# A two-layer graph network: state rows turned by VectorE blocks and DMA instead of TensorE transposes

**Profile.** One profiled execution on the slowest core, in us unless ns is written; L12 is line 12 of the kernel. 1 busy time (PEld: TensorE's weight loads), 2 busy tenths in 40 slices (PEclk: granted clock), 3 DMA queues, 4 the chain that ended last, 5 costly groups with the idle time before them and its releaser, 6 DMA issues.

```text
span 1539.3 us, 21488 instructions
## 1 busy us (share of the span) xinstructions
PE 1486.1 (97%) x7925; PEld 1258.3 (82%) x7925; DVE 951.3 (62%) x2000; ACT 766.5 (50%) x1319; POOL 42.3 (3%) x49
## 2 busy tenths in 40 slices
PE   5899999999899999999999999999999999999996
PEld 4899999999778888888788888878888888888884
DVE  4698777779365666565566655566556557434457
ACT  3899988999434333334334443334433343433332
POOL 0000000000000000000000000000000000000001
PEclk8999999999999999999999999999999999999998
DMA  5002111113220100121001011110100011000002
GB/s 205 29 15 70 55 55 42 55 55 110 97 83 0 56 1 1 55 83 61 24 0 56 0 56 60 51 56 0 55 1 28 0 55 56 0 0 1 0 5 78
DMA packets 35166, 65.74 MB, mean 43 GB/s; under 512 B 2816, under 2 KB 28160, under 8 KB 32128
## 3 DMA queue, kind: packets, MB, share of 16 engines
q1 hardware_dynamic: 35072, 64.50, 12.2%
HBM read 40.38 MB, written 24.12 MB: 42 GB/s over the span
## 4 chain that ended last, share of the span: by engine, by line
PE 92%; DVE 5%; issue 1%; ACT 1%; DMA 1%; SPq 0%; DVEq 0%; ACTq 0%
PE upper L968 26%; PE lower L939 24%; PE lower L968 16%; PE upper L323 10%; PE upper L284 4%; PE lower L296 3%; PE lower L962 3%; PE lower L304 2%; PE upper L265 1%; PE upper L952 1%; PE upper L950 1%; DVE logits L536 1%; DVE logits L530 1%; DMA x_in<-in_x_dram 1%; DVE cand L1285 0%
## 5 line engine op out<-in xcount | busy, mean ns | idle before, releaser
L939 PE MATMUL lower<-adjT_hi,state_hi 128*128 128x512 f32 x768 | 307.4, 400 | 11.2 <-issue 11.2
L939 PE MATMUL lower<-adjT_hi,state_lo 128*128 128x512 f32 x768 | 306.2, 399 | 0.0
L939 PEld LDWEIGHTS lower<-adjT_hi,state_hi 128*128 128x128 f32 x768 | 146.2, 190 | 47.8 <-issue 12.3
L1086 ACT ACTIVATE aT_hi<-lower 128x512 fp32r<-128x512 f32 x96 | 57.4, 598 | 255.3 <-PE lower L939 255.3
L939 PEld LDWEIGHTS lower<-adjT_hi,state_lo 128*128 128x128 f32 x768 | 146.2, 190 | 34.9
L1209 DVE TENSOR_TENSOR aT_lo<-lower,aT_hi 128x512 fp32r<-128x512 f32 x96 | 65.3, 689 | 150.2 <-ACT aT_hi L1086 150.2
L1269 DVE SCALAR_TENSOR_TENSOR reset<-reset,adj_rows 128x512 f32<-128x512 f32 x96 | 66.4, 692 | 143.5 <-ACT reset L1131 143.5
L968 PE MATMUL upper<-aT_hi,gate_lo 128*128 128x512 f32 x384 | 152.0, 396 | 0.0
L968 PE MATMUL upper<-aT_lo,gate_hi 128*128 128x512 f32 x384 | 151.8, 395 | 0.0
L968 PE MATMUL upper<-aT_hi,gate_hi 128*128 128x512 f32 x384 | 151.8, 395 | 0.0
L1150 ACT ACTIVATE cand<-lower,bias 128x512 f32<-128x512 f32 x96 | 66.1, 688 | 138.1 <-DVE adj_rows L1288 103.9
(11 more groups left out here) (149 smaller groups left out, 3373.8 us busy)
## 6 DMA issues: line engine op xcount, KB each, us to landing
x_rows<-in_x_dram SPq DMA_DIRECT2D x8, 1024.0 KB, 8.5
adj_rows<-x_rows SPq DMA_DIRECT2D x8, 1024.0 KB, 4.8
x_in<-in_x_dram SPq DMA_DIRECT2D x7, 1024.0 KB, 6.4
mixed_rows<-mixed SPq DMA_DIRECT2D x14, 512.0 KB, 3.3
out_dram<-adj_rows SPq DMA_DIRECT2D x7, 1024.0 KB, 4.5
adj_rows<-in_adj_dram SPq DMA_DIRECT2D x8, 512.0 KB, 9.8
late_rows<-mixed_rows SPq DMA_DIRECT2D x4, 1024.0 KB, 4.9
x_rows<-late_rows SPq DMA_DIRECT2D x4, 1024.0 KB, 4.9
```

What stands on the lines that cost most here:

```text
L939: last = nc.tensor.matmul(lower[q][:, :], w, m, start=(i == 0), stop=(i == len(prods) - 1))
```

**Timings so far.**

| what | us |
|---|---|
| median of 3 runs (1539.16 to 1541.54) | 1540.1 |
| the profiled execution | 1541.33 |
| span of its profile | 1539.3 |
| PE busy in the span | 1486.1 (97%) |
| DVE busy | 951.3 (62%) |
| ACT busy | 766.5 (50%) |
| chain that ended last, by PE | 92% |
| chain, PE L939 (neighbour sums) | 24% |
| chain, PE L968 (gates) | 26% in `upper` and 16% in `lower` |
| chain, PE L962 (`turn_back`) | 3% |
| chain, PE L950 and L952 (`turn_first`) | 1% each |
| DMA, share of 16 engines | 12.2% |

**Task.**

```python
# x: [8, 1024, 256], adj: [1024, 1024] of zeros and ones, D = 256
x = layernorm(x + attention(x, W, a, beta, adj))      # layer 0, a masked softmax over nodes
h = x                                                 # layer 1, three steps
for _ in range(3):
    a_in = a_out = einsum('nm,bmd->bnd', adj, h)
    av = concatenate([a_in, a_out], axis=-1)
    z = sigmoid(av @ w3.T + b3 + h @ u3.T + bu3)
    r = sigmoid(av @ w4.T + b4 + h @ u3.T + bu3)
    hv = tanh(av @ w5.T + b5 + (r * h) @ u5.T + bu5)
    h = (1 - z) * h + z * hv
out = layernorm(x + h)
```

**Patch.** The 16 `turn_back` transposes of each turn and all `turn_first` matmuls but those of the first batch leave PE. A 128x128 transpose is put together from two parts: DVE transposes each 32x32 block in place (`nc.vector.transpose`), and 16 DMAs from SBUF to SBUF, 64 KB each, move the blocks between the four groups of 32 partitions. This is done in both directions: `turn_state` and `bring_back` make rows of a new state, `turn_rows` and `set_state` make the transposed state of a new batch. To let the DMAs move long lines, the nodes of the transposed tensors are renumbered (group of 32, then tile, then node), in the adjacency too, and the rows are kept in blocks of 32 features. One rows tile and one tile for the turned blocks remain where there were two rows tiles; the layer-0 rows of coming batches are therefore worked on in windows of two tiles, saved to DRAM, and loaded as a whole at a border turn (`load_rows`). The residual goes through the tile of turned blocks. The very last turn back stays on PE. Left out below are declarations, the adjacency's renumbering, and the last turn and tail.

```diff
--- before.py
+++ after.py
+def blocks(ap):
+    return ap.rearrange("p (k a) -> p k a", a=SUB)
+def tile_blocks(ap):
+    return ap.rearrange("p t (k a) -> p k t a", a=SUB)
+def by_rows(ap):
+    return ap.rearrange("p (j t b) -> p j t b", j=ROWS, t=NT)
...
-    last_result = hT[0].rearrange("p a (t f) -> p (a t) f", f=FEAT)
-    rows, x_rows, elu = [shared.state_rows, shared.late_rows], shared.x_rows, shared.elu
+    last_rows = hT[0].rearrange("p a n -> p (a n)").rearrange("p (k t a) -> p k t a", k=BLOCKS, t=NT)
+    rows, turned, elu = shared.state_rows, shared.late_rows, shared.elu
+    unit_m = [shared.x_rows[:, 2 * w:2 * w + 2, :] for w in range(2)]
+    unit_x = [shared.x_rows[:, 4 + 2 * w:6 + 2 * w, :] for w in range(2)]
+    unit_rows = [u.rearrange("p t f -> p (t f)").rearrange("p (k t a) -> p k t a", k=BLOCKS, t=2) for u in unit_x]
+    last_state = turned[:, :, :, :].rearrange("p (k j) t a -> p k (j t a)", k=KC)
+    turned_state = turned[:, :, :, :].rearrange("p (k j) t a -> p k (j t a)", k=KC)
...
+        def load_unit(b, q):
+            w = q % 2
+            known(unit(b, q) - 1, 16 * (window_use(b, q) - 1))
+            sp.wait_ge(x1_ready, unit(b, q) - 1)
+            sp.dma_start(unit_m[w], mixed_in[b, :, quarter(q), :]).then_inc(unit_loaded[w], 16)
+            sp.wait_ge(x1_saved[w], 16 * (window_use(b, q) - 1))
+            sp.dma_start(unit_x[w], x_tiles[b][:, quarter(q), :]).then_inc(unit_loaded[w], 16)
...
+        def save_unit(b, q):
+            sp.wait_ge(x1_ready, unit(b, q) + 1)
+            sp.dma_start(x1[b, :, :, quarter(q), :], unit_rows[q % 2]).then_inc(x1_saved[q % 2], 16)
+        def bring_back(n):
+            known(4 * n + 4, 4 * n - 2, 4 * n)
+            sp.wait_ge(h_lo_ready, 4 * n + 4)
+            for j in range(ROWS):
+                if j % 2 == 0:
+                    sp.wait_ge(state_turned, 4 * n - 4 + j + 2)
+                for i in range(ROWS):
+                    src = turned[SUB * i:SUB * (i + 1), :, :, :].rearrange("p (k j) t a -> p k j (t a)", k=KC)[:, :, j, :]
+                    dst = rows[SUB * j:SUB * (j + 1), :, :, :].rearrange("p (k i) t a -> p k i (t a)", k=KC)[:, :, i, :]
+                    sp.dma_start(dst, src).then_inc(back_loaded, 16)
+        def load_residual(n, b):
+            known(256 * n, 32 * b)
+            sp.wait_ge(back_loaded, 256 * n)
             if not (isinstance(b, int) and b == 0):
-                sp.wait_ge(stored, 16 * b)
-                sp.wait_ge(x1_saved, 16 * b)
-            sp.dma_start(result[:, :, :], x1[b]).then_inc(residual_loaded, 16)
+                saved(b)
+            sp.dma_start(turned[:, :, :, :], x1[b]).then_inc(residual_loaded, 16)
...
+        def load_rows(b):
+            known(QUARTERS * (b - 1), 32 * b)
+            if isinstance(b, int) and b == 1:
+                sp.wait_ge(h_lo_ready, 4)
+            else:
+                sp.wait_ge(y_ready, QUARTERS * (b - 1))
+            saved(b)
+            sp.dma_start(rows[:, :, :, :], x1[b]).then_inc(rows_loaded, 16)
...
+        def set_state(s, b):
+            sp.wait_ge(rows_turned, KC * b)
+            for j in range(ROWS):
+                for i in range(ROWS):
+                    src = turned[SUB * j:SUB * (j + 1), :, :, :].rearrange("p (k i) t b -> p k i (t b)", k=KC)[:, :, i, :]
+                    sp.dma_start(hT[s][SUB * i:SUB * (i + 1), :, j * FEAT:(j + 1) * FEAT], src).then_inc(hT_loaded, 16)
...
+        def turn(pair, j, following=True):
+            n = TURNS * pair + j
+            first = isinstance(n, int) and n == 0
+            b, ahead = finished(pair, j), next_batch(pair, j)
+            last_pair = isinstance(pair, int) and pair == PAIRS - 1
+            if not first:
+                bring_back(n)
+                if b is not None:
+                    load_residual(n, b)
+                    if not (last_pair and j):
+                        load_rows(ahead)
+                        set_state((j + 1) % 2, ahead)
+            units = units_of(pair, j)
+            for at in range(0, len(units), 2):
+                for b_, q in units[at:at + 2]:
+                    save_unit(b_, q)
+                if first and at == 0:
+                    for b_, q in units[2:]:
+                        load_unit(b_, q)
+            if first:
+                load_rows(1)
+            if following:
+                coming = units_of(pair, j + 1) if j < TURNS - 2 else units_of(pair + 1, 1) if j == TURNS - 2 else []
+                for b_, q in coming:
+                    load_unit(b_, q)
+            if first:
+                set_state(1, 1)
+            elif b is not None:
+                store(b)
...
-            def turn_first(n, pair, s):
+            def turn_first():
                 for q, (c, k) in enumerate(PIECES):
-                    if not (isinstance(n, int) and n == 0):
-                        pe.wait_ge(r_ready, 4 * n - 4 + q + 1)
...
-            def turn_back(n, s, q):
+            def turn_back(q):
                 for t in range(2):
                     for k in range(KC):
-                        col = (2 * q + t) * P
                         last = nc.tensor.transpose(lower[q][:, t * FEAT + k * P:t * FEAT + (k + 1) * P],
-                                                   hT[s][:, k, col:col + P], ident[:, :])
+                                                   last_state[:, k, (2 * q + t) * P:(2 * q + t + 1) * P], ident[:, :])
                 last.then_inc(turned_back, 1)
...
                 neighbours(n, pair, step, 0)
-                if step == 0:
-                    if first:
-                        pe.wait_ge(shared.mixed_ready, NT * BATCHES)
-                        pe.wait_ge(shared.turned_hi, shared.uses)
-                    turn_first(n, pair, s)
+                if first:
+                    pe.wait_ge(shared.mixed_ready, NT * BATCHES)
+                    turn_first()
                 neighbours(n, pair, step, 1)
-                back = None
-                if not first:
-                    pe.wait_ge(hT_ready, 4 * n)
-                    back = (y_ready, 8 * pair - 4 if j == 0 else 8 * pair) if j in (0, TURNS - 1) else (h_lo_ready, 4 * n + 4)
-                def back_half(c):
-                    if not first:
-                        pe.wait_ge(aT_lo_ready, 4 * n + 2 * c + 2)
-                        for q in (2 * c, 2 * c + 1):
-                            turn_back(n, 1 - s, q)
-                back_half(0)
                 update(n, pair, step, s, 0)
-                back_half(1)
                 update(n, pair, step, s, 1)
                 reset_gate(n, 0)
-                candidate_neighbours(n, back, 0)
+                candidate_neighbours(0)
                 reset_gate(n, 1)
                 candidate_reset(n, 0)
-                candidate_neighbours(n, back, 1)
+                candidate_neighbours(1)
                 candidate_reset(n, 1)
...
+        def state_hi(n):
+            act.wait_ge(adj_done, 4 * n + 4)
+            act.wait_ge(back_loaded, 256 * n)
             for q in range(4):
-                act.wait_ge(turned_back, 4 * n - 4 + q + 1)
-                nc.scalar.activation(h_hi[:, 2 * q:2 * q + 2, :], lower[q][:, :].rearrange("p (t f) -> p t f", t=2),
-                                     ACT.Copy).then_inc(h_hi_ready, 1)
-        def rows_hi(pair, j):
-            s = int(j == 0)
-            act.wait_ge(adj_done, 4 * (TURNS * pair + j) + 4)
-            act.wait_ge(x1_ready, QUARTERS * (2 * pair + (1 if j == 0 else 2)))
+                nc.scalar.activation(tile_blocks(h_hi[:, quarter(q), :]), rows[:, :, quarter(q), :], ACT.Copy).then_inc(h_hi_ready, 1)
...
+        def rows_hi(n, b):
+            act.wait_ge(adj_done, 4 * n + 4)
+            act.wait_ge(rows_loaded, 16 * (b + 1))
...
             neighbours_hi(n, 1)
+            if inner:
+                state_hi(n)
+            update(n, 0)
+            if inner:
+                act.wait_ge(hT_ready, 4 * n)
+                next_state_hi(n, s, 0)
+            elif not last and not first:
+                rows_hi(n, next_batch(pair, j))
+            update(n, 1)
             exp_unit(2)
-            if j not in (0, TURNS - 1):
-                state_hi(pair, j)
-            elif not last and not first:
-                rows_hi(pair, j)
-            update(n, 0)
             exp_unit(3)
-            if j not in (0, TURNS - 1):
-                next_state_hi(n, j, 0)
-            update(n, 1)
             reset_gate(n, 0)
             reset_parts(n, 0)
             reset_gate(n, 1)
             candidate(n, 0)
             reset_parts(n, 1)
             if first:
-                rows_hi(pair, j)
+                rows_hi(n, 1)
             candidate(n, 1)
-            if j not in (0, TURNS - 1):
-                next_state_hi(n, j, 1)
+            if inner:
+                next_state_hi(n, s, 1)
...
+        def turn_rows(b):
+            dve.wait_ge(rows_loaded, 16 * (b + 1))
+            for k in range(KC):
```

(209 more changed lines are left out.)

123 lines of the change are left out of this document (48 added, 75 removed).

**Estimate beforehand.** PE was taken to bound the gated layer, so work removed from it counts fully unless the replacement makes PE wait: 1540 - 65 + 36 + 10 = 1521 us; predicted 1520 us, range 1483 to 1560.

**Outcome.** The kernel now needs 1.7% more time.

The changed kernel takes 1566.3 us (median of 4 runs, 1565.1 to 1567.8); the kernel before took 1540.5 us (median of 4). The ratio is 1.0168, 95% interval 1.0156 to 1.0181: 1.7% slower.

The account below looks back on a forecast made before the run.

Parts of the forecast that it names:

- What the change takes off TensorE: PE, gated layer: 1.74 us of back transposes in each of 23 turns, 40 us; new-batch matmuls 3.5 us seven times; together 65 us.
- No wait in the inner turns: Inner turns: block transposes end 8 us into the next turn, copies land at 13 to 15, rows read only after 15 us.
- The first border turns: Serial chain ahead of ACT's second z gate, wanted about 32 us into the turn, just fits; 2 us lost to DVE's row transposes.
- The block transposes on DVE: Inner turns: four block transposes on DVE, about 0.7 us each if they run like other 128x512 operations.
- The second border turn: Queue first waits for the preceding result's store, so the chain starts about 6 us later: 7 us waiting, 3 us lower clock.
- The turn behind it: Turn following the second border turn: the prediction gave no loss for it.
- The first two turns: First turn gains a save (2.4 us or more) and a load (4.9) before its new rows: 10 us.
- The end: Last turn and tail: the prediction had no term for them.
- the three border pairs: Three pairs of first and second border turns, with 2 us, 7 us and 3 us lost per pair: 36 us added.
- The strongest way to the other side: 16 small copies take 20 us instead of 6, rows 5 us late in some 20 turns: 1590 us; slower overall given 0.26.

**Why the prediction was wrong.**

The prediction was 1520 us, in the range 1483 to 1560, with slower given 0.26; measured were 1566.3 us.

**The main cause.** The changed kernel is slower because, in three turns of 24, a serial chain on one DMA queue makes TensorE wait some 12 us each, and what is late there is passed on to the next turn. These are turns 6, 12 and 18 of 0 to 23, the second of the two border turns in which a batch ends and another begins; with the turns behind them they lose 76.5 us over the 43.0 us of an undisturbed turn, more than the 65 us that the change takes off TensorE. The chain is: store of the last result, 16 copies of 64 KB, residual load, sum, load of the next batch's rows, their high part, z gate. Two things made it too long. Each copy takes the queue 0.64 us whatever it carries, and directly behind the store some take 1.0 to 1.4 us, so that 16 of them hold it for 11.8 us there. And the store ahead of them waits for a result that DVE scales only at the end of its work, 16 us into the turn. This is shown: with only the store moved behind the copies, with the same transfers and all of the computation, the kernel took 1524.0 us, 0.9905 of the kernel before; with the store left ahead and 12 of 16 copies left out it took 1499.7 us. With a quarter of the bytes in the same 16 copies it still took 1561.3 us, with half of the lines 1560.3 us (one run each).

**What the change takes off TensorE: right.** 65 us were forecast, from 1.74 us of back transposes in 23 turns and 3.5 us for a new batch, seven times. The 15 undisturbed turns went from 44.77 to 43.02 us, 1.75 us each.

**No wait in the inner turns: right, but with two errors that cancel.** Forecast was that DVE's block transposes end 8 us into a turn and that the copies then take 5 us and some latency, so that they land 13 to 15 us in. In turn 5, a first border turn, which begins at 646.1 us, the transposes ended at 654.1, and the last of the 16 copies landed at 660.6, 14.6 us in. The queue shows how:

```profile
648.74 10.44 SPq L905 DMA_DIRECT2D state_rows<-late_rows  x16
```

The first eight copies went while DVE still computed the second half of the state, so that only eight of the 16 had to be paid for behind the transposes. The price forecast for 16 was about that of eight. The first border turns were forecast to lose 2 us each; they lost nothing. The block transposes on DVE were also as forecast, about 0.7 us for 128x512 (from the groups of the changed kernel):

```profile
L1347 DVE STREAM_TRANSPOSE late_rows<-adj_rows 128x512 f32<-128x512 f32 x84 | 54.8, 690 | 27.7 <-DMA adj_rows<-late_rows 25.4
...
L1340 DVE STREAM_TRANSPOSE late_rows<-state_rows 128x1024 f32<-128x1024 f32 x12 | 14.2, 1220 | 0.0
```

**The second border turn: the mechanism right, the size wrong. This is the step that failed.** The prediction saw that the store ahead of the copies delays the chain, and started the copies about 6 us after the usual 8 us, 14 us into the turn. It then gave the 16 copies 6 us, worked out from the time in which 1 MB lands as one transfer (4.9 us), so that they would land 20 us in. They started 16.6 us in, took 11.8 us to issue, and the last landed 1.5 us later, 29.8 us in: 2.6 us by the start and 7 us by the price of the copies. The late start is in part the same price, since DVE stood 3.05 us, ahead of its scaling of the result, for the 16 copies of the other direction, issued from 681.7 us on in the turn before (its timeline):

```profile
693.31 1.30 DVE L1347 STREAM_TRANSPOSE late_rows<-adj_rows 128x512 f32<-128x512 f32 x2 [3.05 <-DMA adj_rows<-late_rows]
```

With 12 of the 16 copies left out, this wait was gone. The landing time of one DMA says what it costs if the queue is then free; the price in the queue is another number and is paid for each instruction (issues of the changed kernel: count, KB each, us to landing):

```profile
state_rows<-late_rows SPq DMA_DIRECT2D x368, 64.0 KB, 2.1
state_rows<-x_rows SPq DMA_DIRECT2D x8, 1024.0 KB, 4.8
```

Forecast were 7 us of waiting and 3 us for the lower clock. The turn lost 16.4 us (59.4 less 43.0): 12.3 of waiting for the z gate, 0.7 before it, 0.9 ahead of the next turn's first matmul, and some 2.4 for the clock. The clock's share was thus about right: the granted clock was 1.2 GHz from 724.9 to 738.5 us, and PE's matmuls started 0.43 us apart from 734.2 to 738.5 where they start 0.23 us apart at 2.4 GHz.

The Trainium skill ("DMA: Bandwidth & Descriptors", Anatomy of one DMA) gives a fit for transfers issued on another path, GpSimd's: 2.0 us and the bytes over 436,000 per us. An estimate by this fit for 64 KB is 2.15 us. The landing of 2.1 us in this trace agrees with it, though these copies are issued by SyncE.

**The turn behind it: missed altogether.** It was forecast to lose nothing. The three of them (turns 7, 13 and 19) lost 8.7, 8.5 and 10.1 us over 43.0. In turn 7, which begins at 748.5 us, the group of copies that sets the new batch's transposed state (740.4 to 752.1 us) holds DVE up in its turning of the new state, the result is scaled later still, its store goes at 765.3 us, and the next 16 copies start 18 us into the turn. ACT makes the high part of what they bring only from 778.9 us on, ahead of its z gates, and PE waits 2.3 us for a z gate besides 2.8 us for the low part of the neighbour sums.

**The first two turns: 10 us forecast, 17 measured.** They took 109.1 instead of 97.7 us, though 5.2 us of work were taken out of them. The save and reload of rows were counted, but not the 16 copies of the transposed state, for which DVE waited 8.2 us, and behind it PE 5.6 us. With 12 of the 16 copies left out, both waits were gone and the two turns took 100.6 us (timeline of DVE in the changed kernel):

```profile
476.48 1.30 DVE L1347 STREAM_TRANSPOSE late_rows<-adj_rows 128x512 f32<-128x512 f32 x2 [8.17 <-DMA adj_rows<-late_rows]
```

**The end: 0 forecast, 7 us measured.** The last turn and the tail grew from 63.0 to 68.3 us with 1.7 us of transposes gone. DVE now scales the result of the batch before only behind the last piece of the state (2.67 us, until 1548.06). Its store goes then, and the sums of the last batch, which are written into the same tile, wait for the store to land, 4.4 us after its issue (the chain that ended last, and the queue):

```profile
1547.41 0.65 DVE adj_rows L1418 x2
1548.06 4.55 issue
1552.61 2.48 DVE adj_rows L1509 x4
```

```profile
1548.09 0.40 SPq L935 DMA_DIRECT2D out_dram<-adj_rows  x1
```

PE's last turn back is not what DVE stood for: it ended at 1549.27. In the kernel before, the same store went at 1512.7 us, during the last turn, and had landed at 1517.2. Scaling and waiting are 7.2 us together, which is the 7.1 lost. No run took this part back, so that its cause rests on the trace; the last turn and tail took 68.3 to 68.4 us in every experiment, so neither the number of copies nor the place of the other stores bears on it.

**The sum.** -65.5 us removed, +76.5 in the six turns at the borders, +16.7 in the first two, +7.1 at the end; and -9.2 for holes that three of these turns had before the change already (51.6, 51.5 and 51.2 us where the other three took 48.3 to 48.5), since the 76.5 us count all that the turns lose after it. Together +25.6 us; the spans differ by 25.9. Forecast for the three border pairs were 36 us: 6 in their first turns, 30 in their second and none behind them. Measured were 0, 49.2 and 27.3. Putting the store behind the copies gave back 45.5 of these 76.5 us, and leaving out 12 of 16 copies 57.0. The strongest way to the other side that the prediction named, copies that take 20 us and come 5 us too late in some 20 turns, at 1590 us, had the price right in kind (each copy has its own) but the place wrong: an ordinary turn has room for it, and a border turn doesn't. Its sum is off too: 20 times 5 us on top of 1521 would be about 1620. That 1566.3 us lies between 1521 and 1590 is no support for it.

**What to carry to other kernels.**

Count DMA instructions as work of the queue that issues them: time them by their spacing on the queue, not by the landing time of one, and multiply by their number. Where one queue serves several purposes, look for the turn in which a transfer that must wait for a late result stands ahead of those that the next work needs; moving one store behind the 16 copies was worth 42 us here. Work moved off a bounding engine is paid for in the turns with the least slack, so do the sum for those turns and for the turn behind each, not for the common one.

**What the runs showed of the hardware.**

A copy from SBUF to SBUF of 64 KB over 32 partitions held the SyncE queue for 0.60 us by its own record, and in a group of 16 the copies followed one another at 0.64 us: 10.4 us for an undisturbed group. With 16 KB (64 lines of 256 bytes) the same group took 10.5 us and with 32 KB (32 lines of 1,024 bytes) 10.3 us. Directly behind a 1 MB store three of the copies took 0.9 to 1.4 us each, in all three cases (11.8, 11.6 and 11.6 us for 16), and the first one landed 4.3 us after its issue where 2.1 is the median. A load of 1 MB over 128 partitions held the same queue for only 0.33 to 0.35 us. Why the small copy costs the queue more than the large load was not tried.
